# Layer norm rows of a four-layer tower normalised by ScalarE, with a bias made by GpSimd

**Profiler page.** The page is one execution under the profiler, slowest core; times in us unless marked ns, Lnnn a source line. Parts: engine busy times, 40 slices in busy tenths (PEclk is TensorE's granted clock), DMA queues, the critical chain, the costliest instruction groups (busy, mean ns, idle before and its releaser), DMA issues.

```text
span 2762.2 us, 68104 instructions
## 1 busy us (share of the span) xinstructions
PE 2363.5 (86%) x22960; PEld 1762.1 (64%) x22960; DVE 1983.9 (72%) x3969; ACT 1664.1 (60%) x4088; POOL 1214.5 (44%) x1469
## 2 busy tenths in 40 slices
PE   3698999988899998899999888999886666579999
PEld 1566667766666776666667666666655444456688
DVE  3777776777777777777777777777776667557763
ACT  1566766657676666666666566666555556576610
POOL 4454444435444544544454444444443445752000
PEclk8899999999999999999999999999998888889999
DMA  6332332233233223323332232233123223433300
GB/s 148 76 68 61 73 55 47 47 64 82 50 76 61 50 47 63 82 48 65 65 58 47 62 56 48 61 67 61 36 48 65 55 54 77 73 120 124 107 9 24
DMA packets 171532, 178.04 MB, mean 64 GB/s; under 512 B 37136, under 2 KB 145552, under 8 KB 171152
## 3 DMA queue, kind: packets, MB, share of 16 engines
q1 hardware_dynamic: 167056, 164.77, 28.1%
q0 software_dynamic: 4096, 8.53, 1.1%
HBM read 125.01 MB, written 48.23 MB: 63 GB/s over the span
## 4 chain that ended last, share of the span: by engine, by line
PE 62%; DVE 16%; issue 11%; ACT 5%; DMA 3%; POOL 2%; DVEq 1%; SPq 1%; ACTq 0%; POOLq 0%
PE ps_c L840 14%; PE ps_c L849 12%; PE ps_a L765 4%; PE ps_c L929 4%; DVE a_x L954 3%; PE ps_a L746 3%; PE ps_st L849 3%; PE ps_s L703 3%; PE ps_s L706 3%; PE ps_st L717 3%; PE ps_st L718 3%; DVE negm L1032 3%; PE ps_c L787 2%; PE ps_a L757 2%; DVE c_x L954 1%
## 5 line engine op out<-in xcount | busy, mean ns | idle before, releaser
L529 POOL TENSOR_TENSOR pr_lo<-pr 128x512 f16<-128x512 f32 x640 | 695.0, 1086 | 1124.5 <-ACT pr L626 1051.7
L597 ACT ACTIVATE shift<-mask_ts,negm 128x128 bf16<-128x128 bf16 x2560 | 811.7, 390 | 199.5 <-DVE negm L1032 199.0
L1032 DVE TENSOR_REDUCE negm<-ps_s 128x4 f32<-128x512 f32 x640 | 436.8, 683 | 267.9 <-PE ps_s L706 267.1
L626 ACT ACTIVATE pr<-ps_st 128x512 f32<-128x512 f32 x640 | 371.4, 580 | 107.7 <-PE ps_st L718 107.6
L717 PE MATMUL ps_st<-ident,shift 128*128 128x128 bf16 x2560 | 375.5, 227 | 45.8 <-ACT shift L597 45.7
L840 PE MATMUL ps_c<-c_xt,w1s 128*128 128x512 f16 x1728 | 401.1, 383 | 9.6 <-DVE act L1122 4.8
L718 PE MATMUL ps_st<-qs,ks 128*128 128x128 f16 x2560 | 375.4, 226 | 4.1 <-issue 4.1
L849 PE MATMUL ps_c<-w2s,hid 128*128 128x256 f16 x3072 | 356.1, 272 | 0.2
L717 PEld LDWEIGHTS ps_st<-ident,shift 128*128 128x128 bf16 x2560 | 259.9, 102 | 91.6 <-ACT shift L597 52.5
L703 PE MATMUL ps_s<-mask_ts,ident 128*128 128x512 bf16 x640 | 257.4, 402 | 64.7 <-DMA ks<-stack_d 49.0
L849 PEld LDWEIGHTS ps_c<-w2s,hid 128*128 128x128 f16 x3072 | 290.7, 98 | 33.8
(11 more groups left out here) (127 smaller groups left out, 3865.1 us busy)
## 6 DMA issues: line engine op xcount, KB each, us to landing
stack_d<-qk_hl SPq DMA_DIRECT2D x80, 512.0 KB, 2.8
qs<-stack_d SPq DMA_DIRECT2D x160, 256.0 KB, 5.0
ks<-stack_d SPq DMA_DIRECT2D x320, 128.0 KB, 5.0
raw_f<-in_L_tok_w_dram SPq DMA_DIRECT2D x8, 1024.0 KB, 6.0
raw_f<-in_L_ffn_W_dram SPq DMA_DIRECT2D x8, 1024.0 KB, 5.3
pr<-in_L_ffn_W_dram SPq DMA_DIRECT2D x7, 1024.0 KB, 6.1
out_dram<-x SPq DMA_DIRECT2D x8, 512.0 KB, 3.1
tokens_d<-c_x SPq DMA_DIRECT2D x4, 512.0 KB, 6.1
```

What stands on the lines that cost most here:

```text
L529: nc.gpsimd.tensor_tensor(pr_lo[:, s % 4].rearrange("p h t -> p (h t)"), flat, hi_view(flat), ALU.subtract).then_inc(p_lo, 1)
L597: last = nc.scalar.activation(shift[:, u % 2, h, :], mask_ts[:, :], ACT.Identity, bias=negm[:, u % 4, h:h + 1])
L626: nc.scalar.activation(pr[:, s % 4], ps_st[s % 2][:], ACT.Exp, scale=SCORE).then_inc(p_exp, 1)
L1032: V.tensor_reduce(negm[:, u % 4, :], ps_s[u % 2][:], AX_X, ALU.max, negate=True).then_inc(mx, 1)
```

**Timings so far.**

- time, median of 3: 2764.22 us (2759.06 to 2766.06)
- span of the profiled execution: 2762.2 us
- PE matmul busy: 2363.5 us, 86%
- VectorE (DVE) busy: 1983.9 us, 72%
- ScalarE (ACT) busy: 1664.1 us, 60%
- GpSimd (POOL) busy: 1214.5 us, 44%
- mean granted TensorE clock: 0.950

**Computes.**

```python
def _layernorm(x, w, b):
    m = jnp.mean(x, axis=-1, keepdims=True)
    v = jnp.mean((x - m) ** 2, axis=-1, keepdims=True)
    return (x - m) * jax.lax.rsqrt(v + EPS) * w + b
...
for l in range(L):
    h = _layernorm(x, ln1_w[l], ln1_b[l])
    q = (h @ wq[l]).reshape(b, t, H, HD)
    k = (h @ wk[l]).reshape(b, t, H, HD)
    v = (h @ wv[l]).reshape(b, t, H, HD)
    scores = jnp.einsum('bthd,bshd->bhts', q, k) * scale
    scores = jnp.where(causal_mask, scores, -jnp.inf)
    attn = jax.nn.softmax(scores, axis=-1)
    ctx = jnp.einsum('bhts,bshd->bthd', attn, v).reshape(b, t, D)
    x = x + (ctx @ w_proj[l] + b_proj[l])
    h2 = _layernorm(x, ln2_w[l], ln2_b[l])
    ff = jax.nn.relu(h2 @ w1[l] + b1[l]) @ w2[l] + b2[l]
    x = x + ff
```

**Change tried.** VectorE's `tensor_scalar` (subtract the mean, multiply by 1/std) is gone. GpSimd makes, beside 1/std, the tile `nm` = -mean/std in two more small operations on 128x4; the first of them waits until the rows of the instance before are written. ScalarE then writes each row block as Identity(scale * x + bias) with scale 1/std and bias `nm`, at the end of its slot 1 (first norm) and of its slot 6 (second norm), after that slot's exponential and PSUM copies. VectorE keeps the statistics.

```diff
+    a_nm = sb("a_nm", [P, GB], F32)
...
+    c_nm = sb("c_nm", [P, GB], F32)
...
-        def inv_std(mv, ve, rs, s_mv, s_ve, s_rs, n):
+        def inv_std(mv, ve, rs, nm, s_mv, s_ve, s_rs, s_nm, s_xn, n):
 
             pool.wait_ge(s_mv, n * GB + GB)
             pool.nop(nofuse=True)
             nc.gpsimd.tensor_scalar(ve[:], mv[:, :, 1], EPS, 1.0, ALU.add, ALU.mult).then_inc(s_ve, 1)
-            pool.wait_ge(s_ve, n + 1)
+            wait(pool, s_xn, n * GB)
+            pool.nop(nofuse=True)
+            nc.gpsimd.tensor_scalar(nm[:], mv[:, :, 0], -1.0, None, ALU.mult).then_inc(s_ve, 1)
+            pool.wait_ge(s_ve, n * 2 + 2)
             nc.gpsimd.tensor_tensor(rs[:], ve[:], half[:], ALU.pow).then_inc(s_rs, 1)
+            pool.wait_ge(s_rs, n + 1)
+            nc.gpsimd.tensor_tensor(nm[:], nm[:], rs[:], ALU.mult).then_inc(s_nm, 1)
...
+        def normalise(dst, rs, nm, s_nm, s_xn, n, g):
+
+            act.wait_ge(s_nm, n + 1)
+            for i in range(GB):
+                nc.scalar.activation(dst[:, i, :], x[:, bass.ds(g * GB + i, 1), :].rearrange("p a d -> p (a d)"), ACT.Identity,
+                                     scale=rs[:, i:i + 1], bias=nm[:, i:i + 1]).then_inc(s_xn, 1)
...
+                if s == 1 and A:
+                    wait(act, a_ready, ua(n, A == "r") - 2)
+                    normalise(a_x, a_rs, a_nm, a_shift, a_xn, n, ga)
+                if C in ("t", "e") and s == LN_C_SLOT + 1:
+                    if C == "e":
+                        act.wait_ge(m_out, (c - TOWER) * 16)
+                    normalise(c_x, c_rs, c_nm, c_shift, c_xn, c, gc)
...
-        def normalise(ln, n, g, dst=None):
-            st, mv, rs, xn, s_st, s_mv, s_rs, s_xn = ln
-            dve.wait_ge(s_rs, n + 1)
-            for i in range(GB):
-                V.tensor_scalar((dst or xn)[:, i, :], x[:, bass.ds(g * GB + i, 1), :].rearrange("p a d -> p (a d)"),
-                                mv[:, i, 0:1], rs[:, i:i + 1], ALU.subtract, ALU.mult).then_inc(s_xn, 1)
...
-                if s == 1 and A:
-                    wait(dve, a_ready, UA - 2)
-                    normalise(ln_a, n, ga)
...
-                if C in ("t", "e") and s == LN_C_SLOT + 1:
-                    if C == "e":
-                        dve.wait_ge(m_out, (c - TOWER) * 16)
-                    normalise(ln_c, c, gc)
```

More of the change, by code:

```diff
@@ L220, in tower_model_kernel @@
     a_stat, a_mvs, a_ves, a_rstd, a_xn = sem("a_stat"), sem("a_mvs"), sem("a_ves"), sem("a_rstd"), sem("a_xn")
+    a_shift, c_shift = sem("a_shift"), sem("c_shift")
     a_ready, a_hi, a_free = sem("a_ready"), sem("a_hi"), sem("a_free")
@@ L533, in step @@
                 if s == 0 and A:
-                    inv_std(a_mv, a_ve, a_rs, a_mvs, a_ves, a_rstd, n)
+                    inv_std(a_mv, a_ve, a_rs, a_nm, a_mvs, a_ves, a_rstd, a_shift, a_xn, n)
                 if isinstance(n, int) and n == 0 and 2 * (s + 1) <= NB - 2 * GB:
@@ L549, in step @@
                 if C in ("t", "e") and s == LN_C_SLOT:
-                    inv_std(c_mv, c_ve, c_rs, c_mvs, c_ves, c_rstd, c)
+                    inv_std(c_mv, c_ve, c_rs, c_nm, c_mvs, c_ves, c_rstd, c_shift, c_xn, c)
                 if C == "t" and s in ROW2_SLOTS:
```

**Outcome.** The edit cost 1.4% of the run time.

The kernel took 2802.26 us (2801.6 to 2802.71), the one before 2763.44 us beside it: ratio 1.0142, 95% interval 1.0129 to 1.0154, so some 39 us slower. The forecast was 2757 us, range 2730 to 2785.

What follows compares the result with a forecast made beforehand. PE was taken to set the pace, waiting at both norms of a step for the normalised rows. 24 us won at the first and 18 us lost at the second gave about 6 us: 2757 us, range 2730 to 2785.

Steps and rivals of the forecast that it cites:

- The second norm loses 0.5 us per instance, 18 us in all: Second norm: rows win nothing, ScalarE's later queue delays the transposed rows' copies, partly hidden; 0.5 us lost, 18 over 36 instances.
- The first norm wins 0.6 us per instance, 24 us in all: First norm: rows end 1.2 us earlier, but shift tiles queue behind them; 0.6 us won, 24 us over 40 instances.
- A shorter gap of PE may keep its clock up: First norm: PE's shorter gap may also keep its clock up; no size given.
- VectorE's freed time is worth nothing of its own: Both norms: some 214 us freed on VectorE is worth nothing of its own where PE and ScalarE end last.
- The way in which I might be wrong: ScalarE's later shifts and copies delay PE 1.0 us per second norm, first wins nothing: about 2800 us; chance of slower 0.32.

**Why the prediction was wrong.**

The forecast was 2757 us (2730 to 2785), 6 or 7 us faster than the kernel before; the kernel took 2802 us. A step of the kernel has 16 slots, each with one exponential on ScalarE; 30 of the steps are full tower steps, and times inside a step are counted from the start of slot 6's exponential, in the median of these 30.

**The main cause.** The kernel became 39 us (1.4%) slower because at the second norm, in slot 6 of each step, the rows themselves came later and so did the work behind them in ScalarE's queue: PE's first feed-forward product starts 7.46 us after that slot's exponential instead of 6.18, and the step never gets these 1.3 us back. With only the second norm moved to ScalarE the kernel took 2801.99 us (ratio 1.0142, as the full change); with only the first norm moved, 2761.61 us (0.9992, interval 0.9981 to 1.0003). Two parts make the loss, each also shown by itself:

- GpSimd's two extra operations stand in the chain. Statistics, GpSimd, rows, transposes, copies and feed-forward wait for each other, so the operations on 4 elements of 0.23 and 0.20 us, with the steps between, make the bias ready 0.6 us later than 1/std was. With the second norm on ScalarE and these two operations left out, the kernel took 2777.63 us (ratio 1.0043) and the feed-forward started at 6.85 us; with them it took 2801.99 us, and the feed-forward started at 7.48 us. That is 0.63 us for this part.
- ScalarE runs its program in order, and four row blocks hold it for 2 us. Behind them stand one `qk_hl` copy (a key product), four `shift` tiles (the attention's), an exponential and the `c_xt` copies (the transposed rows). PE waits for both kinds of copy, each by way of a second half that VectorE makes from it: 0.27 us for `qk_hl` and 0.15 us for `c_xt`, where before it waited for neither. This part is 0.67 us, from 6.18 to 6.85. With four unused operations of that size on ScalarE and the rows still in time from VectorE, the kernel took 2783.79 us (1.0064), the `c_xt` copies began 4.77 instead of 3.56 us after the exponential, and the feed-forward came 0.59 us later.

0.63 and 0.67 us make the 1.3 us. With GpSimd's chain alone added and VectorE still writing the rows, the kernel took 2782.45 us (1.0062), but the feed-forward in the tower came only 0.44 us later: VectorE's rows started 0.61 us later and then took 2.07 us instead of 2.24, as the one block beside GpSimd's `pr_lo` (an operation of the attention) took 1.10 us instead of 1.27. Slots 6 to 9 of the tower steps lost 14.1 us in that kernel and another 15.6 us were lost in the rotary steps, where two of VectorE's row blocks ran beside `pr_lo` and took 1.1 us each; the full change lost 6.0 us there. So the two single ratios, 1.0064 and 1.0062, can't simply be added up to 1.0142.

**"The second norm loses 0.5 us per instance, 18 us in all": this step failed.** I had named both parts: some 0.4 us more of GpSimd, and a queue of ScalarE 1.3 to 1.7 us later. I then took four row blocks for 1.7 us, so that with 0.4 us of GpSimd they came to 2.1 us, no more than VectorE's 2.25 us, and counted nothing for the rows. Four blocks take 2.08 us, and GpSimd's last result was ready 1.14 us after the exponential (the bias) instead of 0.53 (1/std); so the rows ended 0.55 us later (3.36 against 2.81 us), and PE waited 1.05 us for them instead of 0.50. And I looked at the `c_xt` copies alone and let PE's other work of the slot hide most of the queue's delay. That work is itself held up by the `qk_hl` copy in the same queue. The `c_xt` copies came 1.92 us later (5.48 against 3.56) and the feed-forward 1.28, so only 0.6 of the 1.9 us were hidden. Measured loss 44 us (38.3 in the tower steps, 6.0 in the rotary ones), where I had 18.

**"The first norm wins 0.6 us per instance, 24 us in all": this step failed too, nothing measurable was won.** The rows do come earlier, as I said: in the median tower step the transposes start 3.36 us after the exponential of slot 1 instead of 4.23. But behind the rows stand the `shift` tiles, an exponential and the copy `cxt`, and VectorE, now idle, waits for that copy (3.34 us in one step). I had followed the queue only as far as the `shift` tiles. With the first norm alone moved the kernel took 2761.61 us against 2763.13, and the interval leaves room for a gain of 5 us at most. Slots 1 to 4 shrank by 6.8 us over 30 tower steps with the full change, but by 7.0 us with the second norm alone moved, where this place was left as it was; so the 6.8 us can't be put down to the first norm. In one step at full clock VectorE was busy for 8.67 of 9.19 us of this stretch before; with the first norm alone on ScalarE, ScalarE is busy for 8.93 of 9.58 us. That ScalarE is now the limit there is my reading of these shares; no run changed ScalarE's work in it.

**"A shorter gap of PE may keep its clock up": no gain is seen.** Before, a step whose slots 1 to 4 ran at a granted clock of 1.00 took 9.19 us there and one at 0.83 took 10.15 us: at the lower of its two levels (1.2 and 2.4 GHz) a transpose took 417 ns instead of 272. After, a step at 1.00 took 9.51 us, and three at 0.82 or 0.83 took 9.55, 9.55 and 9.95 us. The 10 tower steps that took 9.2 us before took 9.5 us on average after the change, the 17 that took 9.9 to 10.8 us took 9.6 (three at the start of a layer are left out). That fits ScalarE as the limit, busy for 8.9 to 9.2 us in each of those four steps. The mean clock of the whole kernel was 0.950 before and 0.949 after.

**"VectorE's freed time is worth nothing of its own": this holds.** 190 us of its work went away (I had 214) and the kernel is slower.

**The way in which I might be wrong** was put down as 1.0 us at each second norm and nothing won at the first, 2800 us. That is what happened, at 1.3 us and 2802 us, though I had put the delay down to shifts and copies only, and 0.63 of the 1.3 us came from the later bias; that the totals agree so closely is in part luck. My sum of 24 won and 18 lost should also have read 2758 us, not 2757.

Two statements of the Trainium skill bear on this. "ScalarE: Activation LUTs", section "Rules for kernel authors", budgets about 0.3 us per operation with a bias pointer plus about 0.83 ns per element, which is an estimate of 0.51 us for 256 elements; in the trace one took 583 to 602 ns, somewhat more, and four in a row 2.07 us, as each starts before the one ahead of it has ended. "SBUF — State Buffer", section "SBUF: two separate sides", says that a VectorE operation in a two-port mode, or with two SBUF inputs against a GpSimd one that reads SBUF, and a GpSimd operation lock each other out of a shared pair of ports, and that ScalarE never waits for them. The trace fits: at the second norm the row block beside GpSimd's `pr_lo` took VectorE 1.27 us in the median tower step and ended 0.15 us after `pr_lo`, the other three took 0.40 us each, while ScalarE's took 0.60 and 0.59 us. Which mode VectorE's operation ran in isn't shown, and no run here took GpSimd's work away from VectorE's rows, so the cause of the spread stays unproven.

**What to carry to other kernels.**

Balance by busy time (72% against 60%) says nothing about where an operation can go. In a kernel where each engine runs a fixed order, count what an inserted block delays: go down the receiving engine's list to every instruction that PE waits for, directly or by way of another engine, and not only to the most obvious one (here `qk_hl` as well as `c_xt`). Only the receiving engine's idle time up to there, and PE's own work ahead of that wait, can hide the delay. Two tiny operations (0.2 us each) put between a statistic and its use cost their full length and the steps between them (here 0.6 us) at every repetition if that chain has no slack. And before a difference in one stage is put down to a change there, look at the same stage in a kernel that left it alone: here it shrank by as much.

**What the runs showed of the hardware.**

Four Identity operations of 128x256 took ScalarE 2.07 to 2.08 us with fp32 output and 2.08 us with half-precision output; one took 586 ns in the median, where a 128x512 copy from PSUM took about 596 ns on average and a 128x128 `shift` tile 390 ns. In a row they start 0.5 us apart. A single-precision row block on VectorE took 397 ns at best and 2018 ns at worst in the kernel before; at the second norm, beside GpSimd's `pr_lo`, it took 1.27 us (median of the tower steps), where ScalarE's took 0.60. GpSimd's 1/std on 128x4 took 1.02 us, and 1.49 to 1.56 us in rotary steps where it started just behind a VectorE sum of 128x512.
